# Attention 1's tail in the first batch's order, and GpSimd's sums behind the shares and by whole pairs

### What does this kernel compute?

```python
x = x + _L0_xattn_ref(_layernorm(x, axis=-1), ctx_1024, ...)
x = x + _L0_ffn_ref(_layernorm(x, axis=-1), ...)
x = x + _L1_xattn_ref(_layernorm(x, axis=-1), ctx_1024, ...)   # attention 1
x = x + _L1_ffn_ref(_layernorm(x, axis=-1), ...)               # layer 4

# the core of layer 4, for hidden_states of (b, t, c); x = hidden_states as n rows
xn = x / jnp.maximum(jnp.linalg.norm(x, axis=-1, keepdims=True), 1e-12)
logits = xn @ sn - jax.nn.sigmoid(gates)
gated = jax.nn.relu(logits)
...
w = jax.nn.softmax(masked, axis=-1)              # the shares, 16 per row
def moe_proj(p):
    y = jnp.einsum('nc,ech->neh', x, p)
    return jnp.einsum('ne,neh->nh', w, y)
q, k, v = moe_proj(q_proj), moe_proj(k_proj), moe_proj(v_proj)
...
attn = jax.nn.softmax(scores, axis=-1)
o = jnp.einsum('bts,bsh->bth', attn, v).reshape(n, h)
z = jnp.einsum('ne,nh->enh', w, o)
out = jnp.einsum('enh,ehc->nc', z, o_proj)
```

### What was edited?

- Attention 1's tail: DVE does batch 0's residual, variance and norm before and between batch 1's division and residual; PE turns batch 0's values one step earlier and projects batch 0 before it turns batch 1's values; ACT copies batch 0's turned output between the two copies of batch 1's values. The variance with EPS now comes from the nine columns of statistics, so GpSimd's addition of EPS goes; the bare variance, for the row norm of layer 4, is a second short aggregate on DVE. The zero products of 512 columns stand in other places: four around the turn of batch 1's values, two after the turn of its output, two before the logits and one after them.
- Attention 0's tail loses its three zero products; both bias products and both turns stand together.
- Layer 4: the norm of batch 1 stands behind batch 0's shares. GpSimd begins its sums only when the shares of both batches are set.
- Units: GpSimd adds whole pairs of 256 columns into a buffer and folds the two halves at the end of a row; three buffers of scaled pairs stand for two. In the last row ACT takes four units of eight, DVE four. DVE's join of the outputs of batch 0 moves behind its second unit of the last row.

```diff
@@ -51,7 +51,8 @@
 PAIR = 2
 UNITS = E1 // PAIR
 ROWS = ((1, "values"), (0, "outputs"), (1, "outputs"))
-UBY_ACT = ((0, 2, 5), (0, 3, 6), (0, 2, 5))
+UBY_ACT = ((0, 2, 5), (0, 3, 6), (0, 2, 4, 6))
+USCALED = 3
 UBY_DVE = tuple(tuple(g for g in range(UNITS) if g not in units) for units in UBY_ACT)
...
@@ -201,7 +198,8 @@
     place.close()
     aside = [sb(f"aside{m}", [128, W]) for m in range(ASIDE)]
     scaled = [sb(f"scaled{m}", [128, W]) for m in range(SCALED)]
-    uscaled = [sb(f"unit_scaled{m}", [128, PAIR, D]) for m in range(2)]
+    uscaled = [sb(f"unit_scaled{m}", [128, PAIR, D]) for m in range(USCALED)]
+    usum = sb("unit_sums", [128, PAIR, D])
     acc = [sb(f"qkv{m}", [128, W]) for m in range(B)]
 
     odd, side = [p[:, 0:W] for p in pve], [tile(attn[1], b, W) for b in range(B)]
...
@@ -335,10 +333,7 @@
                 pool.wait_ge(var_r, m + 1)
                 if m == 0:
                     pool.wait_ge(ones_set, 3)
-                of = mv[:, b, 1:2] if with_eps(m) else rstd[:, b:b + 1]
-                if not with_eps(m):
-                    link(pool.tensor_scalar(of, mv[:, b, 1:2], EPS, None, ALU.add))
-                pool.tensor_tensor(rstd[:, b:b + 1], of, mhalf[:, 0:1], ALU.pow).then_inc(rstd_r, 1)
+                pool.tensor_tensor(rstd[:, b:b + 1], mv[:, b, 1:2], mhalf[:, 0:1], ALU.pow).then_inc(rstd_r, 1)
 
             def low(c):
                 whole, h, l, _ = chunk(c)
@@ -418,9 +413,11 @@
                 rstd_of(3 * B + b)
                 pool.wait_ge(rstd_r, 3 * B + b + 1)
                 link(pool.tensor_tensor(row, of, of, ALU.mult))
-                link(pool.tensor_tensor(row, row, mv[:, b, 1:2], ALU.mult))
+                pool.wait_ge(bare_r, b + 1)
+                link(pool.tensor_tensor(row, row, bare[:, b, 1:2], ALU.mult))
                 link(pool.tensor_scalar(row, row, float(D), TINY, ALU.mult, ALU.max))
                 pool.tensor_tensor(row, row, mhalf[:, 0:1], ALU.pow).then_inc(rn_r, 1)
+            pool.wait_ge(w1_r, B)
             for b in range(B):
                 for m, e in enumerate(BY_ACT[b]):
                     n = count_to(BY_ACT, b, e)
@@ -435,10 +432,14 @@
                 for m, g in enumerate(UBY_ACT[row]):
                     n = count_to(UBY_ACT, row, g)
                     pool.wait_ge(usc_r, n)
-                    part = uscaled[(n - 1) % 2]
-                    for c in range(1 if m == 0 else 0, PAIR):
-                        link(pool.tensor_tensor(into, part[:, 0, :] if m == 0 else into, part[:, c, :], ALU.add))
-                    pool.sem_inc(uside_r, 1)
+                    if m == 1:
+                        pool.wait_ge(usum_r, row)
+                        pool.tensor_tensor(usum[:], uscaled[(n - 2) % USCALED][:], uscaled[(n - 1) % USCALED][:], ALU.add).then_inc(uside_r, 2)
+                    if m > 1:
+                        pool.wait_ge(uside_r, n - 1)
+                        pool.tensor_tensor(usum[:], usum[:], uscaled[(n - 1) % USCALED][:], ALU.add).then_inc(uside_r, 1)
+                pool.wait_ge(uside_r, n)
+                pool.tensor_tensor(into, usum[:, 0, :], usum[:, 1, :], ALU.add).then_inc(usum_r, 1)
 
         @block.vector
         def _(dve):
@@ -449,7 +450,11 @@
                 if m == 0:
                     dve.wait_ge(x_in, 16)
                 link(dve.bn_stats(stat[:, b, 0:6], x[:, b, :]))
-                dve.bn_aggr(mv[:, b, :], stat[:, b, 0:9 if with_eps(m) else 6]).then_inc(var_r, 1)
+                dve.bn_aggr(mv[:, b, :], stat[:, b, :]).then_inc(var_r, 1)
+
+            def bare_variance(b):
+
+                dve.bn_aggr(bare[:, b, :], stat[:, b, 0:6]).then_inc(bare_r, 1)
 
             def normed(m):
                 b = m % B
@@ -538,10 +543,10 @@
                 pv_copy(n, 0)
                 pv_copy(n, 1)
                 weigh(n)
-                weigh(n + 1)
-                residual(n)
-                moments(B * p)
                 if layer == 0:
+                    weigh(n + 1)
+                    residual(n)
+                    moments(B * p)
                     residual(n + 1)
                     moments(B * p + 1)
                     normed(B * p)
@@ -549,9 +554,14 @@
                     rest(p, 0)
                     rest(p, 1)
                 else:
+                    residual(n)
+                    moments(B * p)
+                    bare_variance(0)
+                    weigh(n + 1)
+                    normed(B * p)
                     residual(n + 1)
-                    normed(B * p)
                     moments(B * p + 1)
+                    bare_variance(1)
 
             link.on(dve.memset(stat[:, :, 6:8], 0.0))
             link(dve.memset(stat[:, :, 8:9], D * EPS))
@@ -736,14 +746,14 @@
                 into, other, weighed = unit_sums(row)
                 dve.wait_ge(uadd_r, PAIR * count_to(UBY_DVE, row, UBY_DVE[row][-1]))
                 link(dve.tensor_tensor(into, into, other, ALU.add))
-                dve.wait_ge(uside_r, count_to(UBY_ACT, row, UBY_ACT[row][-1]))
+                dve.wait_ge(usum_r, row + 1)
                 dve.tensor_tensor(into, into, weighed, ALU.add).then_inc(acc_r if kind == "values" else put_r, 1)
 
             rest(3, 0)
             shares(0, 0)
-            normed(3 * B + 1)
             shares(0, 1)
             shares(0, 2)
+            normed(3 * B + 1)
             for m, e in enumerate(BY_DVE[0]):
                 add(0, e)
                 if m == 1:
@@ -768,9 +778,10 @@
                 for b in range(B):
                     if step in ATTEND_DVE[b]:
                         attend(b, ATTEND_DVE[b].index(step))
-            join_units(1)
             for g in UBY_DVE[2]:
                 add_unit(2, g)
+                if g == UBY_DVE[2][1]:
+                    join_units(1)
             join_units(2)
 
         @block.scalar
...
@@ -841,8 +852,13 @@
                     high(c)
                 exps(n, range(PER))
                 exps(n + 1, range(PER))
-                pv_copy(n + 1)
-                ot_copy(n)
+                if layer:
+                    pv_copy(n + 1, (0,))
+                    ot_copy(n)
+                    pv_copy(n + 1, (1,))
+                else:
+                    pv_copy(n + 1, range(2))
+                    ot_copy(n)
                 if layer == 0:
                     act.wait_ge(table_in, 1)
                     act.activation(table[:], ebase[:], ACT.Silu).then_inc(table_in, 1)
@@ -935,10 +951,10 @@
                 act.wait_ge(unit_r, n + 1)
                 if kind == "outputs":
                     act.wait_ge(w16_r, b + 1)
-                if k >= 2:
-                    act.wait_ge(uside_r, k - 1)
+                if k >= USCALED:
+                    act.wait_ge(uside_r, k - USCALED + 1)
                 for c in range(PAIR):
-                    mm = act.activation(uscaled[k % 2][:, c, :], RING[(B * E1 + n) % R][:, c * D:(c + 1) * D], ACT.Identity,
+                    mm = act.activation(uscaled[k % USCALED][:, c, :], RING[(B * E1 + n) % R][:, c * D:(c + 1) * D], ACT.Identity,
                                         scale=unit_weight(row, PAIR * g + c))
                 mm.then_inc(usc_r, 1)
@@ -1132,6 +1148,19 @@
                     keep_clock(1, G[1][:, 1, :])
                     values(n, 1)
                     scores_turned(n + 1)
+                    values(n, 2)
+                    values(n, 3)
+                    values(n + 1, 0)
+                    turn_values(n)
+                    values(n + 1, 1)
+                    values(n + 1, 2)
+                    turn_o(n)
+                    values(n + 1, 3)
+                    project_o(n)
+                    keep_clock(1, bank[0])
+                    turn_values(n + 1)
+                    keep_clock(3, bank[0])
+                    return
                 values(n, 2)
                 values(n, 3)
                 values(n + 1, 0)
@@ -1165,15 +1194,13 @@
             turn_o(1)
             project_o(1)
             bias_kv1(0)
-            keep_clock(1, bank[0])
+            bias_kv1(1)
             turn_t(1, 0)
+            turn_t(1, 1)
             project_kv1(0)
             pe.wait_ge(simsq_set, 1)
             pe.wait_ge(ones_set, 3)
             pe.matmul(KV1[0][:, W:W + E1], ones[:], simsq[:], start=True, stop=True).then_inc(simn2, 1)
-            turn_t(1, 1)
-            bias_kv1(1)
-            keep_clock(2, bank[0])
             pe.wait_ge(small_in, 16)
 
             def up(e):
@@ -1319,12 +1346,12 @@
                 pe.matmul(M[0][:, b * E1:(b + 1) * E1], tile(tT, b), sn[:], start=True, stop=True).then_inc(lg1_r, 1)
 
             turn_o(B + 1)
-            keep_clock(1, bank[0])
+            keep_clock(2, bank[0])
             project_o(B + 1)
-            keep_clock(2, bank[0])
             turn_t(3, 0)
             keep_clock(2, bank[0])
             logits(0)
+            keep_clock(1, bank[0])
             product(0, 0)
             for e in range(1, 4):
```

(13 more changed lines are left out.)

### What does the profiler show before the change?

One profiled execution on the slowest core, in us unless ns is written; L12 is line 12 of the kernel. 1 busy time (PEld: TensorE's weight loads), 2 busy tenths in 40 slices (PEclk: granted clock), 3 DMA queues, 4 the chain that ended last, 5 costly groups with the idle time before them and its releaser, 6 DMA issues.

```text
span 105.2 us, 2441 instructions; the slowest of 8 cores (103.5 to 105.2 us)
## 1 busy us (share of the span) xinstructions
PE 89.5 (85%) x862; PEld 70.7 (67%) x862; DVE 71.2 (68%) x208; ACT 53.8 (51%) x136; POOL 60.4 (57%) x106
## 2 busy tenths in 40 slices
PE   5999996998969699999886699789992899899860
PEld 1599653762658699996864266279982798788850
DVE  4752886327616826787588732678999869999892
ACT  4124627664497776592740756136642134656640
POOL 7981497002589998449999600483288036272780
PEclk9999999999999999999999999999999579999999
DMA  2989999997100000000000000000000000000000
GB/s 95 147 213 382 412 241 280 333 386 296 83 16 0 0 0 6 0 0 0 6 0 0 0 6 0 0 0 0 0 6 3 0 0 0 0 0 6 0 25 25
DMA packets 2765, 7.80 MB, mean 74 GB/s; under 512 B 313, under 2 KB 1473, under 8 KB 2626
## 3 DMA queue, kind: packets, MB, share of 16 engines
q1 hardware_dynamic: 2610, 7.52, 23.2%
q10 hardware_dynamic: 144, 0.13, 0.4%
HBM read 7.52 MB, written 0.13 MB: 73 GB/s over the span
## 4 chain that ended last, share of the span: by engine, by line
PE 49%; DVE 32%; issue 8%; ACT 7%; POOL 2%; DVEq 0%; POOLq 0%; ACTq 0%
DVE neg_max L487 6%; PE banks L1202 6%; PE banks L1055 5%; PE banks L81 4%; PE banks L83 3%; PE banks L82 3%; PE banks L1039 3%; PE banks L1084 3%; PE banks L1046 3%; PE banks L981 3%; PE banks L998 2%; DVE qkv L704 2%; DVE q L494 2%; PE banks L1020 2%; DVE pv L704 2%
## 5 line engine op out<-in xcount | busy, mean ns | idle before, releaser
L346 POOL TENSOR_TENSOR proj_qkv_low<-proj_qkv,proj_qkv_high 128x384 fp32r<-128x384 f32 x16 | 15.6, 1005 | 4.8 <-ACT proj_qkv_high L785 4.8
L81 PE MATMUL banks<-proj_qkv_high,tT_high 128*128 128x256 f32 (+1 forms) x40 | 13.7, 342 | 2.6 <-DVE qkv L704 2.5
L824 ACT ACTIVATE probs<-banks 128x512 f32<-128x512 f32 x16 | 8.3, 602 | 9.2 <-PE banks L1055 9.2
L82 PE MATMUL banks<-proj_qkv_low,tT_high 128*128 128x256 f32 (+1 forms) x40 | 12.6, 316 | 0.0
L83 PE MATMUL banks<-proj_qkv_high,tT_low 128*128 128x256 f32 (+1 forms) x40 | 12.6, 316 | 0.0
L487 DVE TENSOR_REDUCE neg_max<-banks 128x16 f32<-128x2048 f32 x4 | 9.2, 2288 | 2.7 <-PE banks L1055 2.7
L81 PEld LDWEIGHTS banks<-proj_qkv_high,tT_high 128*128 128x128 f32 x40 | 8.3, 206 | 3.5 <-DVE qkv L704 3.0
L915 ACT ACTIVATE scaled<-banks,ex 128x384 f32<-128x384 f32 (+1 forms) x11 | 5.9, 532 | 8.2 <-PE banks L83 8.2
L981 PE MATMUL banks<-warm 128*128 128x512 bf16 x24 | 8.3, 421 | 1.1 <-POOL warm L357 1.1
L1202 PE MATMUL banks<-ew,hidden 128*128 128x128 f32 x64 | 8.3, 277 | 0.9 <-ACT vaug L800 0.9
L1202 PEld LDWEIGHTS banks<-ew,hidden 128*128 128x128 f32 x64 | 7.7, 191 | 1.1 <-issue 1.0
(11 more groups left out here) (209 smaller groups left out, 250.3 us busy)
## 6 DMA issues: line engine op xcount, KB each, us to landing
proj_qkv<-in_proj_qkv SPq DMA_DIRECT2D x4, 768.0 KB, 14.4
ew<-in_ew SPq DMA_DIRECT2D x4, 512.0 KB, 7.3
proj_o<-in_proj_o SPq DMA_DIRECT2D x1, 1024.0 KB, 19.9
attn<-in_attn SPq DMA_DIRECT2D x1, 384.0 KB, 8.2
attn<-in_attn SPq DMA_DIRECT2D x2, 128.0 KB, 3.3
rows<-in_rows SPq DMA_DIRECT2D x1, 140.0 KB, 6.8
x_res<-in_x ACTq DMA_DIRECT2D x1, 128.0 KB, 2.4
ctx<-in_ctxT SPq DMA_DIRECT2D x1, 128.0 KB, 2.2
```

What stands on the lines that cost most here:

```text
L81: pe.matmul(out, ah, bh, start=first, stop=False)
L82: pe.matmul(out, ah, bl, start=False, stop=False)
L346: pool.tensor_tensor(l, whole, f32(h), ALU.subtract).then_inc(w_low, 1)
L824: act.activation(probs[b][:, j], G[b][:, j, :].rearrange("p (q s) -> p q s", s=S), ACT.Exp, scale=SCALE).then_inc(exp_r, 1)
```

### How fast was the old version?

| | us |
|---|---|
| time, median of 3 runs (lowest to highest) | 107.21 (107.13 to 107.25) |
| time of the profiled execution | 107.04 |
| its span, slowest core | 105.2 |
| spans of the 8 cores | 103.5 to 105.2 |
| DVE busy / PE busy / POOL busy / ACT busy | 71.2 / 89.5 / 60.4 / 53.8 |

### What did the forecast say?

The prediction took layer 4 as bound by VectorE, whose pace also binds TensorE through the ring. Its terms, 0.4 + 1.6 - 0.6 + 0.9 - 0.4 = 1.9 us gained, gave 105.3 us, range 104.2 to 106.8 us.

### Faster or slower?

The edit cost 1.6% of the run time.

The changed kernel took 108.85 us in the median of its 4 runs (108.46 to 109.37), the kernel before 107.23 us in the same rounds (107.13 to 107.26): a ratio of 1.0156, with an interval of 1.0113 to 1.0199. Ratios leave out executions more than 1.5% above the fastest of their own kernel; all four of the changed kernel's were alike, so none fell under that.

What follows compares the result with a forecast made beforehand.

Steps and rivals of the forecast that it cites:

- The start: First 10 us of the kernel, with the first weights' load: the prediction had no term for it, so nothing in the sum.
- Batch 0's norm at the end of attention 1 comes 1.0 us earlier: Attention 1's tail, batch order turned round: norm about 1.0 us earlier, of which 0.4 us gained at the first weighted add.
- Batch 1's shares gain 1.6 us: Layer 4's shares: with GpSimd's sums held back, the 128x16 product gives about 0.8 us and its neighbours as much: 1.6 us.
- The held sums: Layer 4: they run until about 84 us, the first join may wait and long VectorE steps meet them: 0.6 us lost.
- TensorE's clock keeps 0.9 us: Batch 1's products in layer 4: shorter waits on VectorE let most cores keep the clock, counted as 0.9 us gained.
- The end loses 0.4 us: Kernel's end: GpSimd finishes with a whole-pair add and a fold, VectorE's shorter list ends sooner but waits: 0.4 us lost.
- a slower case of about 108.0 us: Attention 0's dropped zero products and the wait for batch 1's norm lower the clock, held sums delay the join; slower: 0.11.

### Why was the prediction wrong?

The main cause of the measured 1.6 us lies in the first 10 us of the kernel, in which the change adds, drops and moves no instruction. In the profiled execution of the changed kernel (109.37 us) the first key and value weights landed late on two cores. On the slowest core TensorE waited 1.35 us for them, and its two groups of key products took 2.05 and 1.91 us in place of 1.23 and 1.06 us. So attention 0's first score maximum ended 2.83 us later than on an undisturbed core. From there to the last join (VectorE's addition of GpSimd's sum to its own) the two took 89.81 and 89.75 us; and the slowest core sets the time. In the other three executions one or two cores show the same mark, spans of 106.5 us or more beside 105.8 or less on the others, but their starts were not traced. By their times, 107.13 to 107.26 us, none of the four executions of the kernel before in that comparison was of that kind.

Run again in rounds with it, the changed kernel took 107.30 to 110.51 us and the kernel before 106.77 to 111.57 us, at a ratio of 1.0039 (0.9993 to 1.0085): no difference that can be measured. Of the 23 executions of the kernel before 12 had a slowest core at 106.4 us or more, and of the 12 of the changed kernel 7 had one at 106.5 or more. As far as these runs tell, the first comparison caught only executions without such a core on one side and only ones with it on the other. Why a load lands late in one execution and not in another stays open; that the new program has no part in how often it happens is not shown. The later comparisons ran on two different chips, and which one ran the first is not on record.

The forecast was 105.3 us, so it missed also without the late load: from the first maximum to the last join the changed kernel took 89.75 us, the kernel before 89.7 us in the middle of its cores. The steps, one by one:

- The start stands in the sum at nothing: this is the step that made the loss. In the profiled execution the slowest core ended at 107.5 us and the slowest core without a late load at 105.5, so the start cost 2.0 us there. The one profile before showed no late core: the first maximum ended at 12.90 to 13.37 us on all eight. But the range of 104.2 to 106.8 us was missed without it too, as the shortest execution of the changed kernel took 107.30 us; for that the steps in layer 4 account.
- Batch 0's norm at the end of attention 1 comes 1.0 us earlier: it did, by 1.03 us (its end, counted from the first maximum, moved from 55.00 to 53.97). But of this 0.4 us was to reach the first weighted add, VectorE's first product times its share, and that add starts 0.27 us later (59.43 to 59.70). The term had the wrong sign: batch 1's norm, now behind batch 0's residual and shares, starts 1.3 us later (57.08 to 58.39), and TensorE, which waits 0.47 us for it, holds the fifth product, the first that VectorE adds, behind its turn.
- Batch 1's shares gain 1.6 us when GpSimd's sums no longer run beside them: right. The product of 128x16 in the shares went from 0.99 to 0.17 us, and with nothing but GpSimd's wait for both batches' shares put into the kernel before, the last share was set 1.7 us earlier. The Trainium skill, "SBUF — State Buffer", section "SBUF: two separate sides", says that VectorE and GpSimd share one pair of ports as an exclusive lock, which a VectorE operation needs if it runs in a 2-port mode, or if it has two inputs in SBUF while GpSimd's operation reads SBUF. The trace agrees in what it can show: beside the held sums an add from PSUM took 0.61 us as without them, the add from an SBUF copy 0.98 in place of 0.61 us.
- The held sums, GpSimd's sums of batch 0 that now begin only behind both batches' shares, give back 0.6 us: this is the step inside layer 4 that failed. The wait was foreseen and its price was too low: they gave back nearly all. With the hold alone in the kernel before, the join waited 1.19 us for GpSimd and its steps took 1.07 and 0.89 us beside the next sums; it ended 73.21 us after the first maximum, and 73.28 us in the kernel before on the one core whose clock did not fall. So 0.07 us was left of the 1.7. GpSimd's five sums of batch 0 take 5.6 us and end 5.9 us after the last share, and VectorE, done with its own adds, waits 1.2 us for them.
- TensorE's clock keeps 0.9 us: right on most cores. In batch 1's products the granted clock read 1.00 in place of 0.83 on seven of eight cores, where TensorE's wait for VectorE's adds had shrunk from 2.04 to 0.45 us, and the join came 0.9 us earlier in the middle of the cores. But the held sums opened another wait: TensorE stands 1.70 to 1.72 us for the first join. On one core of the profile the clock fell behind it, to 0.50 between 88 and 90 us, and that core ended at 105.5 us; one such core among eight is enough. Seven cores had the same wait and kept the clock, so the wait alone does not decide it.
- The end loses 0.4 us: mis-sized. It lost 0.92 us, 5.76 in place of 4.84 us from the end of batch 1's low output part, the step ahead of batch 1's output products, to the last join. VectorE's shorter list did not end sooner, as the forecast had it: the join that was moved between the last units takes 0.85 and 0.83 us beside GpSimd's adds, where its steps took 0.29 us. With the old unit sums put back in the changed kernel the stretch took 4.85 us and the whole from the first maximum 88.82 us.

The forecast also named a slower case of about 108.0 us, through the clock falling in further stages and a delayed first join. That it lies near the measured time is luck: the two slow cores have mean clocks of 0.993, against 0.984 on most cores before, and their first join ended 73.5 us after the first maximum, 74.4 us in the middle of the cores before.

In sum, the shares' gain went to the join's wait, and the clock's 0.9 us to the longer end. On cores that kept their clock in both kernels, the stretch from the first maximum to the last join grew from 88.65 to 89.75 us: 0.92 us at the end and 0.2 us up to the first join (73.28 to 73.48 us). With GpSimd's wait alone put into it, the kernel before took 106.50 us (ratio 0.9882, 0.9784 to 0.9981), the one part of the change that won by itself of the two tried alone, on four executions and with an interval that ends just under 1; the new unit sums put alone into the kernel before lost (108.20 us, 1.0058, 1.0014 to 1.0102). The tails of the two attentions were not run alone. As an estimate from two profiles, they lose 0.3 us: the stretch took 88.56 us in the kernel before with GpSimd's wait alone, and 88.82 us in the changed kernel with the old unit sums, which has that wait and the tails.

### What carries over to other kernels?

Moving an engine's work out of the way of another pays only up to the next place where the second needs the result: ask when the moved work ends, what it frees, and who stands waiting for it then. Before a difference of some per cent is put down to a change, line the cores up at a milestone ahead of it; here the late cores of the profile were late before the changed part began. And a time that the slowest of eight cores sets needs more than four executions when the start differs from one execution to the next.

### What did the runs show of the hardware?

- The first weights' landing differs from core to core and execution to execution: ScalarE waited 1.0 to 1.7 us for them on the eight cores of the kernel before, 1.1 to 2.7 us in the kernel after. Executions of one program, the kernel before, took 106.72 to 111.57 us in the later sessions and 107.13 to 107.26 us in the first.
- At the start TensorE's products took up to about twice as long while the record of the granted clock read 1.00 (4.4 to 10.0 us). Waits of 0.72, 0.96, 1.03 and 1.35 us ahead of the key products were followed by 2.05 and 1.91 us for the two groups of them; waits of 0.86, 0.96 and 1.10 us on other cores were not, and the groups took 1.13 and 1.06 us. The length of the wait alone does not decide it. The Trainium skill, "TensorE: Matmul & The Clock Gate", section "What's actually happening", says that the point of the rise differs from run to run, because the gate's window runs freely of the kernel's start. The traces agree: without any wait for the weights the first key products took anything from 1.05 to 2.05 us.
- A load issued 0.9 us later, behind two others, was waited for 1.8 to 3.4 us longer.
